# Selective scan and attention layer: four interleaved units of 512 tokens, repeated rows through DRAM, both scan products on GpSimd

## The edit

The kernel is written anew around four units of 512 tokens (two per sequence). There is no loop: each engine has one straight program in which the steps of several units are interleaved, the prologue of the next unit placed among the scans of the present one, and the attention of the unit before as well. Delta, delta times x, and B and C are stored to DRAM and loaded back with repeated rows (`keep_...`, `load_...`), in place of the selecting matmuls. Both products of the scan, the drive and hc, run on GpSimd. The last states of a chunk are kept by ScalarE for the next chunk. The convolution is on TensorE throughout; the skip term is a matmul into the bank of the sum. Scores use q and k in fp32, 32 rows a head, and the sum of the probabilities comes from TensorE. Inputs go in two packed loads of weights, and x in four. A cut of the diff, of which the orders of the engines are the longest part:

```diff
-        NDEC, NDRV, NST, NHC = 6, 4, 12, 4
...
+        NREP, NDRV, NST, NHC = 4, 6, 8, 8
+        drep_sb = sb("drep_sb", [128, NREP, CT])
+        durep_sb = sb("durep_sb", [128, NREP, CT])
+        brep_sb = sb("brep_sb", [128, NG, CT])
+        crep_sb = sb("crep_sb", [128, NG, CT])
         drive_sb = sb("drive_sb", [128, NDRV, CT])
         state_sb = sb("state_sb", [128, NST, CT])
         hc_sb = sb("hc_sb", [128, NHC, CT])
-        y_sb = dt_sb
-
-        convw_sb = decay_sb[:, 0:2, :].rearrange("p a t -> p (a t)").rearrange("p (j d) -> p j d", j=DCONV)
...
+            def keep_delta(u, h):
+                sp.wait_ge(S["delta_ready"], count("delta_ready", u, h + 1))
+                sp.dma_start(delta_d[u, h], delta_sb[:, h, :]).then_inc(delta_kept[h], 16)
+
+            def keep_du(u, h):
+                sp.wait_ge(S["du_ready"], count("du_ready", u, h + 1))
+                sp.dma_start(du_d[u, h], du_sb[:, h, :]).then_inc(du_kept[h], 16)
...
+            def load_delta(u, h, j):
+                sp.wait_ge(delta_kept[h], 16 * (u + 1))
+                if 2 * u + h > 0:
+                    sp.wait_ge(S["decay_ready"], TILES * u + 16 * h - NREP + j + 1)
+                sp.dma_start(drep_sb[:, j, :], delta_d[u, h, 32 * j:32 * j + 32, :]
+                             .rearrange("d (a t) -> d a t", a=1).to_broadcast([32, NS, CT])).then_inc(drep_loaded[j], 16)
+
+            def load_du(u, h, j):
+                sp.wait_ge(du_kept[h], 16 * (u + 1))
+                if 2 * u + h > 0:
+                    sp.wait_ge(S["drive_ready"], (TILES * u + 16 * h - NREP + j) // 2 + 1)
+                sp.dma_start(durep_sb[:, j, :], du_d[u, h, 32 * j:32 * j + 32, :]
+                             .rearrange("d (a t) -> d a t", a=1).to_broadcast([32, NS, CT])).then_inc(durep_loaded[j], 16)
...
+            def load_b(u, g):
+                sp.wait_ge(bc_kept, 16 * (u + 1))
+                if u > 0:
+                    sp.wait_ge(S["drive_ready"], count("drive_ready", u - 1, 8 + 2 * g + 2))
+                sp.dma_start(brep_sb[:, g, :], bc_d[u, 4 * g:4 * g + 4, :].rearrange("(a n) t -> a n t", a=1)
+                             .to_broadcast([DS, NS, CT])).then_inc(brep_loaded[g], 16)
...
+            load_delta(1, 0, 0)
+            load_delta(1, 0, 1)
+            load_delta(1, 0, 2)
+            load_c(1, 2)
+            load_delta(1, 0, 3)
+            load_du(1, 0, 2)
+            load_du(1, 0, 3)
+            load_b(1, 3)
+            load_c(1, 3)
+            keep_delta(2, 0)
...
+            def drive(u, m):
+                j, g = 2 * m % 4, m // 2 % NG
+                if g == 0:
+                    for i in (j, j + 1):
+                        pool.wait_ge(durep_loaded[i], 16 * (2 * u + m // 8 + 1))
+                if m < 8 and m % 2 == 0:
+                    pool.wait_ge(brep_loaded[g], 16 * (u + 1))
+                k = TILES // 2 * u + m
+                if k >= NDRV // 2:
+                    pool.wait_ge(S["state_ready"], 2 * k - NDRV + 2)
+                slot = 2 * k % NDRV
+                nc.gpsimd.tensor_tensor(drive_sb[:, slot:slot + 2, :], durep_sb[:, j:j + 2, :],
+                                        twice(brep_sb[:, g, :]), ALU.mult).then_inc(S["drive_ready"], 1)
+
+            def hc(u, m):
+                g = m // 2 % NG
+                k = TILES // 2 * u + m
+                if m < 8 and m % 2 == 0:
+                    pool.wait_ge(crep_loaded[g], 16 * (u + 1))
+                pool.wait_ge(S["state_ready"], 2 * k + 2)
+                if k >= NHC // 2:
+                    pool.wait_ge(S["hc_summed"], (k - NHC // 2) // 2 + 1)
+                slot = 2 * k % NHC
+                nc.gpsimd.tensor_tensor(hc_sb[:, slot:slot + 2, :], state_sb[:, slot:slot + 2, :],
+                                        twice(crep_sb[:, g, :]), ALU.mult).then_inc(S["hc_ready"], 1)
...
+            drive(1, 4)
+            hc(1, 2)
+            drive(1, 5)
+            hc(1, 3)
+            drive(1, 6)
+            hc(1, 4)
+            hc(1, 5)
+            drive(1, 7)
+            drive(1, 8)
+            max_parts(0)
+            for n in range(6, 9):
+                hc(1, n)
+            for n in range(9, 12):
...
+            def decay(u, t):
+                j, g, h = t % 4, t // 4 % NG, t // 16
+                if g == 0:
+                    act.wait_ge(drep_loaded[j], 16 * (2 * u + h + 1))
+                if u == 0 and t == 0:
+                    act.wait_ge(a_ready, 2)
+                k = TILES * u + t
+                if k >= 2:
+                    act.wait_ge(S["state_ready"], k - 1)
+                col = (4 * h + j) * NG + g
+                nc.scalar.activation(bank(k % 2), drep_sb[:, j, :], ACT.Exp,
+                                     scale=nega_sb[:, col:col + 1]).then_inc(S["decay_ready"], 1)
+
+            def keep_last(u, k):
+                act.wait_ge(S["state_ready"], count("state_ready", u, 4 * k + 4))
+                at = 4 * k % NST
+                nc.scalar.activation(last_sb[:, 4 * k:4 * k + 4], state_sb[:, at:at + 4, CT - 1],
+                                     ACT.Copy).then_inc(S["last_stored"], 1)
...
+            decay(1, 18)
+            probs(0, 2)
+            probs(0, 3)
+            decay(1, 19)
+            for n in range(4, 10):
+                probs(0, n)
+            decay(1, 20)
+            log_tables()
+            inverse_sum(0, 0)
+            probs(0, 10)
+            probs(0, 11)
+            decay(1, 21)
...
-                def spread_one(q, s, k, src):
-
-                    pr, c, _, _ = scan_tile(8 * q)
-                    h, j = (2 * pr + s) // 4, (2 * pr + s) % 4
-                    return mm(bank(k + s), C("selD")[:, 128 * j:128 * j + 128], src[:, c, h, :], start=True, stop=True)
...
-                def drive(k):
-
-                    _, c, ng, _ = scan_tile(2 * k)
-                    if ng == 0:
-                        dve.wait_ge(S["durep_ready"], count("durep_ready", k // 4 + 1))
-                    if k in (0, 4):
-                        dve.wait_ge(S["brep_stored"], count("brep_stored", 2 * c + 2))
-                    if k >= 2:
-                        dve.wait_ge(S["state_ready"], count("state_ready", 2 * k - 2))
-                    slot = 2 * k % NDRV
-                    nc.vector.tensor_tensor(drive_sb[:, slot:slot + 2, :], banks(DU_BANK, 2),
-                                            twice(brep_sb[:, c, ng, :]), ALU.mult).then_inc(S["drive_ready"], 1)
...
+            def residue(u, h):
+                dve.wait_ge(S["u_ready"], count("u_ready", u, h + 1))
+                nc.vector.scalar_tensor_tensor(out=u_sb[:, h, :], in0=u_sb[:, h, :], scalar=-1.0, in1=eb_sb[:, h, :],
+                                               op0=ALU.add, op1=ALU.subtract).then_inc(S["resid_ready"], 1)
+
+            def relu_log(u, h):
+                dve.wait_ge(S["log1p_ready"], count("log1p_ready", u, h + 1))
+                nc.vector.tensor_tensor(rl_sb[:, h, :], rl_sb[:, h, :], lb_sb[:, h, :],
+                                        ALU.add).then_inc(S["relulog_ready"], 1)
+
+            def delta(u, h):
+                dve.wait_ge(S["relulog_ready"], count("relulog_ready", u, h + 1))
+                dve.wait_ge(S["resid_ready"], count("resid_ready", u, h + 1))
+                nc.vector.tensor_tensor(delta_sb[:, h, :], rl_sb[:, h, :], u_sb[:, h, :],
+                                        ALU.subtract).then_inc(S["delta_ready"], 1)
+
+            def delta_x(u, h):
+                dve.wait_ge(S["delta_ready"], count("delta_ready", u, h + 1))
+                nc.vector.tensor_tensor(du_sb[:, h, :], delta_sb[:, h, :], xs_sb[:, u % 2, h, :],
+                                        ALU.mult).then_inc(S["du_ready"], 1)
+
+            def scan(u, t):
+                k = TILES * u + t
+                dve.wait_ge(S["decay_ready"], k + 1)
+                if k % 2 == 0:
+                    dve.wait_ge(S["drive_ready"], k // 2 + 1)
+                    if k >= NST:
+                        dve.wait_ge(S["hc_ready"], (k - NST) // 2 + 1)
+                if k >= NST and k % 4 == 0 and (k - NST) // TILES % NC == 0:
+                    v, at = (k - NST) // TILES, (k - NST) % TILES
+                    dve.wait_ge(S["last_stored"], count("last_stored", v, at // 4 + 1))
+                first = 0.0
+                if u % NC:
+                    first = last_sb[:, t:t + 1]
+                nc.vector.tensor_tensor_scan(state_sb[:, k % NST, :], bank(k % 2), drive_sb[:, k % NDRV, :], first,
+                                             ALU.mult, ALU.add).then_inc(S["state_ready"], 1)
...
+            def gate_y(u, h):
+                dve.wait_ge(S["hc_summed"], count("hc_summed", u, 4 * h + 4))
+                dve.wait_ge(S["zs_ready"], count("zs_ready", u, h + 1))
+                if u > 0:
+                    dve.wait_ge(S["outproj_ready"], count("outproj_ready", u - 1, 1))
```

(354 more changed lines are left out.)

2284 lines of the change are left out of this document (1238 added, 1046 removed).

## What the kernel has to compute

```python
def selective_scan(x, delta, A, Bp, Cp, D_skip):        # x: 256 channels, 16 states each
    def step(h, inp):
        x_t, d_t, B_t, C_t = inp
        dA = jnp.exp(d_t[:, :, None] * A)
        h = dA * h + d_t[:, :, None] * B_t[:, None, :] * x_t[:, :, None]
        y_t = jnp.sum(h * C_t[:, None, :], axis=-1)
        return (h, y_t)
    ...
    return ys.transpose(1, 0, 2) + x * D_skip

# mamba_block: rmsnorm, in_proj to x_ssm and z, causal conv of 4 taps, silu,
#   delta = softplus(dt_raw @ dt_w.T + dt_b), selective_scan, y * silu(z), residual + y @ out_proj_w.T
# attention_block: rmsnorm, 4 heads of 32 with 2 key/value heads, causal softmax, o_w, residual,
#   rmsnorm, silu(gate) * up, down (341 wide), residual
h = mamba_block(x, ...)
a = attention_block(h, ...)
x = _layernorm(x + a)
x = _layernorm(x + ffn(x))                               # 128 -> 512, gelu, 512 -> 128
```

## The kernel as it stood

| | |
|---|---|
| time, median of three | 612.89 us (608.78 to 614.27) |
| profiled execution: time, span | 612.54 us, 610.7 us |
| granted TensorE clock, mean | 0.861 |
| TensorE (matmul) busy | 448.1 us, 73% |
| VectorE busy | 461.8 us, 76% |
| ScalarE busy | 279.9 us, 46% |
| GpSimd busy | 179.9 us, 29% |

### Profiler output for the unedited kernel

One profiled execution on the slowest core, in us unless ns is written; L12 is line 12 of the kernel. 1 busy time (PEld: TensorE's weight loads), 2 busy tenths in 40 slices (PEclk: granted clock), 3 DMA queues, 4 the chain that ended last, 5 costly groups with the idle time before them and its releaser, 6 DMA issues. The chain is left out here.

```text
span 610.7 us, 5936 instructions
## 1 busy us (share of the span) xinstructions
PE 448.1 (73%) x1770; PEld 161.9 (27%) x1780; DVE 461.8 (76%) x506; ACT 279.9 (46%) x431; POOL 179.9 (29%) x98
## 2 busy tenths in 40 slices
PE   4875566666666878989978676666576677989886
PEld 1321111111111344333633111111110123434335
DVE  5799978998994576755277997899999747866624
ACT  4475333333334634773829623333332254476573
POOL 3015546556642100000000444566555311000010
PEclk9987887786768889999999877767777979999999
DMA  6000000000000000001010000000000000000000
GB/s 221 0 1 2 0 0 1 1 0 1 0 1 0 1 1 1 2 0 36 0 39 0 1 1 0 0 1 0 0 1 1 1 0 1 1 2 1 2 34 34
DMA packets 1763, 5.89 MB, mean 10 GB/s; under 512 B 320, under 2 KB 320, under 8 KB 1600
## 3 DMA queue, kind: packets, MB, share of 16 engines
q1 hardware_dynamic: 1728, 5.47, 2.4%
HBM read 4.42 MB, written 1.05 MB: 9 GB/s over the span
## 5 line engine op out<-in xcount | busy, mean ns | idle before, releaser
L308 POOL TENSOR_TENSOR hc_sb<-state_sb,crep_sb 128x1024 f32<-128x1024 f32 x64 | 150.3, 2349 | 123.8 <-DVE state_sb L753 113.5
L1080 PE MATMUL ps<-hc_sb,c_sb 128*32 128x512 f32 x256 | 89.0, 782 | 82.5 <-POOL hc_sb L308 70.9
L441 ACT ACTIVATE ps<-ps,nega_sb 128x512 f32<-128x512 f32 x112 | 74.1, 662 | 153.1 <-DVE state_sb L753 145.0
L719 DVE TENSOR_TENSOR drive_sb<-ps,brep_sb 128x1024 f32<-128x1024 f32 x64 | 78.1, 1222 | 18.7 <-PE ps L1005 17.2
L753 DVE TENSOR_TENSOR_SCAN state_sb<-ps,state_sb,drive_sb 128x512 f32<-128x512 f32 x64 | 78.7, 1266 | 0.0
L810 DVE TENSOR_REDUCE negmax_sb<-ps 128x1 f32<-128x128 f32 (+7 forms) x64 | 45.8, 752 | 21.0 <-PE ps L1112 20.7
L1005 PE MATMUL ps<-du_sb,c_sb 128*128 128x512 f32 x64 | 52.6, 967 | 8.9 <-DVE drive_sb L719 8.9
L753 DVE TENSOR_TENSOR_SCAN state_sb<-ps,drive_sb 128x512 f32<-128x512 f32 x48 | 55.8, 1204 | 0.0
L500 ACT ACTIVATE brep_sb<-ps 128x512 f32<-128x512 f32 (+3 forms) x96 | 41.4, 494 | 31.1 <-PE ps L1149 28.0
L319 POOL TENSOR_TENSOR delta_sb<-delta_sb,b_sb 128x512 f32<-128x512 f32 x4 | 4.2, 1040 | 165.5 <-DVE delta_sb L882 165.5
L1080 PEld LDWEIGHTS ps<-hc_sb,c_sb 128*32 128x32 f32 x256 | 10.4, 121 | 144.8 <-POOL hc_sb L308 116.7
(11 more groups left out here) (160 smaller groups left out, 715.1 us busy)
## 6 DMA issues: line engine op xcount, KB each, us to landing
x_sb<-x SPq DMA_DIRECT2D x3, 512.0 KB, 3.5
w_sb<-wts SPq DMA_DIRECT2D x1, 1365.0 KB, 8.6
out<-decay_sb SPq DMA_DIRECT2D x4, 256.0 KB, 2.2
c_sb<-cst SPq DMA_DIRECT2D x1, 593.0 KB, 5.6
decay_sb<-convw SPq DMA_DIRECT2D x1, 512.0 KB, 6.7
w_sb<-wts SPq DMA_DIRECT2D x1, 314.5 KB, 6.0
b_sb<-b SPq DMA_DIRECT2D x1, 0.5 KB, 6.0
```

What stands on the lines that cost most here:

```text
L308: nc.gpsimd.tensor_tensor(hc_sb[:, slot:slot + 2, :], state_sb[:, st:st + 2, :], twice(crep_sb[:, c, ng, :]), ALU.mult).then_inc(S["hc_rea ...
L441: nc.scalar.activation(decay_tile(i), bank(s), ACT.Exp, scale=nega_sb[:, col:col + 1]).then_inc(S["decay_ready"], 1)
L719: nc.vector.tensor_tensor(drive_sb[:, slot:slot + 2, :], banks(DU_BANK, 2), twice(brep_sb[:, c, ng, :]), ALU.mult).then_inc(S["drive_ready ...
L1080: mm(bank(4 + c, rows=slice(32 * j, 32 * j + 32)), C("sum"), hc_sb[:, i % NHC, :], start=(ng == 0), stop=(ng == NG - 1)).then_inc(S["hc_su ...
```

## Forecast, written ahead of the run

The prediction took GpSimd, running both products of the scan, as the floor of the scans: 42 us of prologue + 354 us of scans + 185 us of tail = 581 us, range 545 to 628 us.

## On the chip

The edit cost 9.8% of the run time.

The kernel after the change takes 672.36 us (median of four runs, 668.86 to 674.04), against 613.11 us before: a ratio of 1.0977 with a 95% interval of 1.0922 to 1.1032. It is slower by about 59 us. The profiled execution took 671.72 us, its span 669.8 us. Executions that took over 1.5% longer than the fastest of the same kernel are left out of the ratios; this bears on one run alone, with q and k in bf16 on 32 rows, whose five executions took 582.14 to 599.16 us and whose profile is of one of 597.26 us.

The account below looks back on a forecast made before the run.

Parts of the forecast that it names:

- the way to the other side: Fixed engine orders stall one another, GpSimd only 75% busy: scans 401 us, kernel 628 us; slower by over 1% given 0.20.
- the rest of unit 2: After the last scan: unit 2 from its transposed scores on, estimated at 70 us, before all of unit 3.
- Step 1: Prologue before the first product: half as many tokens but a DRAM store and load back, kept at 42 us.
- Step 2: Scan stretch: 128 GpSimd products of 2349 ns one after another, 301 us, at 85% busy 354 us.
- Step 3: After the last scan, little overlap: 70 us for unit 2's remainder, then 115 us for unit 3, together 185 us.
- What I feared: In the scan stretch, VectorE steps with both operands in SBUF may take 1900 ns beside a busy GpSimd.

## Afterwards

### Why the prediction was wrong

The prediction was 581 us, 5% faster: 42 us of prologue, 354 us from the first drive (the product with B) to the last hc (the product with C), and a tail of 185 us behind the last scan. The kernel took 672.36 us against 613.11, a ratio of 1.0977 (1.0922 to 1.1032); its three stretches are 48, 401 and 221 us.

**The step that failed.** The prediction set no price on attention's matmuls. It added up the work of GpSimd and VectorE beside the scans, noted for TensorE that the spreading matmuls go (nearly full it stood only in the way to the other side), and took the pace of the tail from the kernel before. The matmuls of attention, from the scores to the weighting, hold TensorE 264 us after and 160 us before (busy times of their groups, added up), and this made two terms too small: the scans by 47 us (401 for 354) and unit 3 in the tail by 34 us (149 for 115).

**The main cause.** The change computes the attention scores in fp32 with 32 rows a head, where the kernel before used stacked bf16 parts on 96 and 128 rows. At the lower granted clock (0.50) a pair of heads and 512 queries takes TensorE 2.08 us in fp32 and 0.61 us in bf16. With q and k kept in bf16 and nothing else changed (the scores are then rounded; the kernel before kept more bits) it took 587.91 us, a ratio of 0.9585 (0.9542 to 0.9628) to the kernel before. That one line is worth 672.36 − 587.91 = 84 us, more than the whole loss of 59 us. The terms of the sum then come out near the prediction: in an execution of 597.26 us the prologue takes 47 us, the scans 371, the rest of unit 2 62 and unit 3 114. Attention's matmuls then hold TensorE 171 us, not far from the 160 of before. The bf16 scores alone hold it 43 us, less than the 87 us of the stacked parts before (132 us in fp32); what the stacked parts would give in the new order was not run.

**How it adds up.** Before, prologues and scans took 322 us and attention with all behind it 288 us, one after the other. With everything after the first residual sum left out, the stretch of 401 us takes 338 us, 57 more than the 281 us of before (two scans of 127 us and a prologue of 27 us). With the drive on VectorE as well it takes 318 us, so 20 of the 57 us come with the drive on GpSimd, and the other 37 are not explained. Overlap took 288 − 221 = 67 us off the end, and the work beside the scans put 401 − 338 = 63 us back on them. So overlap gave 4 us, and the loss is the 57 us of the longer scans and 7 us of the longer prologue. With bf16 scores (there with q on 128 rows; 591.79 us) the tail is 173 us and the scans take 365 us: overlap then gives 288 − 173 − 27 = 88 us and pays for them.

**Step 1, a prologue of 42 us: a small miss.** It took 48 us; the row of before, from which the 42 are taken, has 41. GpSimd's first product waited 32.1 us for the load of delta times x, which comes back from DRAM.

**Step 2, GpSimd's 301 us of products at 85% busy, 354 us: the products were right, the share was not.** 128 products took 302.9 us, but the stretch was 401 us, 75% busy, the very case that the prediction had named as the way to the other side. With everything after the first residual sum left out the chain does better than I assumed: 299.20 us busy of 338, 89%. From 310 to 340 us TensorE was busy 30.00 of 30 us at a clock of 0.50, and its sums for the scan stood in that order: GpSimd waited 14.07 us for one of them, and 16.74 us for the row maxima of unit 1. With bf16 scores the same two waits were 7.14 and 6.90 us, and the stretch 371 us. So the fp32 scores cost it 30 of the 63 us; the other 33 are not divided between the rest of attention and the feed-forward blocks. Putting the drive back on VectorE did not help: GpSimd then waited 242.7 us before hc, the stretch grew to 437 us, and the kernel took 706.49 us. In that run the order of VectorE was not laid out anew, so what a good order with the drive there would give is open.

**Step 3, a tail of 185 us: mis-sized for unit 3.** I took the pace of attention from the kernel before, in which the clock was granted (0.92 over the first attention stage) and the scores were bf16, and did not price the fp32 scores of the diff. Unit 3 took 149 us (519 to 668 us) where I had 115. From the last row maximum to the last weighting it needs 68 us (558 to 626 us), with TensorE busy 64.44 of them at a clock of 0.50. Unit 2's rest took 70 us (449 to 519 us), as predicted, but in part by luck: its first 28 us too stood at half the clock with fp32 scores, and with bf16 scores it took 62 us.

**What the clock has to do with it.** With q of each head on 128 rows, zero outside its 32, still in fp32, the clock was 0.94 to 1.00 in unit 3's stretches, 68 us became 56, and the kernel took 640.6 us. So 32 us are to be had by this layout, if the scores stay in fp32. They are not in the scores, which took a pair of heads 1.98 us on 128 rows at the full clock and 2.08 us on 32 rows at half the clock, but in the matmuls around them. In bf16 on 32 rows the clock was still 0.50 to 0.66 in unit 3 and the time was no worse than in bf16 on 128 rows (587.91 and 591.79 us). So the fp32 scores weigh more than the layout (84 us against 32), and the two gains do not add up. The Trainium skill, "TensorE: Matmul & The Clock Gate", in "Part 1: The HAM clock gate", knows two levels of the clock, 1.2 and 2.4 GHz, which agrees with the 0.50 and 1.00 here. The Trainium skill also says there that activity releases the throttle; here TensorE was busy 30.00 of 30 us and stayed at 0.50, so on this point the trace differs, as far as busy time in the profile is that activity.

**What I feared and what did not matter.** Three of the four kinds of VectorE's steps with two SBUF operands in the prologue took 1203 to 1488 ns on average beside GpSimd (the fourth 670 ns), but VectorE was busy only 261.36 of the 401 us.

### What to carry to other kernels

When work is moved into the shadow of another stage, price it on the engine where it now competes, in its new form: here the scores went from bf16 to fp32, and that undid nearly all that the overlap gave. Look for 32-row matmuls in stretches where TensorE is full: their granted clock may be half, as it was here, and a profile of the old layout doesn't show it. Separate "the stage alone" from "the stage with its neighbour" by leaving the neighbour out; 338 against 401 us said at once how much of the time was the neighbour's.

### What the runs showed of the hardware

- The granted clock was 0.50 (1.2 GHz) while TensorE was busy 30.00 of 30 us with matmuls of which the scores held 32 rows, and 0.56 and 0.50 in the row maxima and transposed scores of unit 3. With the scores on 128 rows, same columns, still fp32, it was 1.00 and 0.94 in these two; in bf16 on 128 rows 0.73 and 0.91, in bf16 on 32 rows 0.50 and 0.66. What decides it is left open.
- Two heads on different 32 rows ran side by side: at a clock of 0.50 the four matmul records of two heads in fp32 took 2.08 us, and 3.78 us in the run with q on 128 rows, where each head held all rows. The Trainium skill, "TensorE: Matmul & The Clock Gate", in "Why this matters for your kernels", says that matmuls of few rows run concurrently on distinct row groups; the trace agrees. On 128 rows at the full clock the same took 1.98 us, so for the scores the two layouts came out even, and the matmuls around them gained from the clock.
- GpSimd's product of 128x1024 took 2368 ns on average beside VectorE without the drive, and 2944 ns (scans alone) when VectorE ran the drive with both operands in SBUF. The Trainium skill, "GPSIMD Engine Reference", in "Key points", says that GpSimd shares its SBUF interfaces with VectorE and contends with instructions of two SBUF inputs; the trace agrees, with 24% here.
